# Ranks ahead of the addition of sums, the copy of packed numbers behind the addition of rows, and the packed numbers in bank 6

**Trace summary.** The page is one execution under the profiler, slowest core; times in us unless marked ns, Lnnn a source line. Parts: engine busy times, 40 slices in busy tenths (PEclk is TensorE's granted clock), DMA queues, the critical chain, the costliest instruction groups (busy, mean ns, idle before and its releaser), DMA issues.

```text
span 2452.4 us, 72325 instructions
## 1 busy us (share of the span) xinstructions
PE 2122.7 (87%) x23228; PEld 1901.2 (78%) x23228; DVE 1691.3 (69%) x4536; ACT 1120.0 (46%) x2379; POOL 1696.4 (69%) x1654
## 2 busy tenths in 40 slices
PE   2256899999999559999999999999999999999998
PEld 1244777787778458888888888888888888888885
DVE  8866777787778766666666666666666666666662
ACT  0004778887888443333333333333333333333332
POOL 5376777777777136777777777777777777777771
PEclk7567999999999769999999999999999999999999
DMA  2001111111111032333333333333333333333332
GB/s 71 1 18 30 26 27 28 28 27 26 27 28 26 5 88 59 72 72 71 72 71 71 71 71 71 71 71 71 71 71 71 71 71 71 71 71 72 71 72 35
DMA packets 348839, 134.22 MB, mean 55 GB/s; under 512 B 306125, under 2 KB 323379, under 8 KB 348707
## 3 DMA queue, kind: packets, MB, share of 16 engines
q1 hardware_dynamic: 298308, 80.80, 14.8%
q0 software_dynamic: 50400, 51.71, 12.4%
HBM read 124.84 MB, written 7.51 MB: 54 GB/s over the span
## 4 chain that ended last, share of the span: by engine, by line
PE 71%; DVE 10%; issue 8%; POOL 7%; DVEq 3%; DMA 1%; ACT 0%; SPq 0%; POOLq 0%; PEld 0%; PEldq 0%; ACTq 0%
PE psum L1705 16%; PE psum L1653 14%; PE psum L1719 10%; PE psum L1523 8%; POOL rows L646 6%; PE psum L1554 6%; PE psum L1663 4%; PE psum L1644 4%; PE psum L1685 2%; PE psum L1544 2%; DVEq L1106 2%; DVE acc L1102 1%; PE psum L1674 1%; PE psum L1490 1%; PE psum L1534 1%
## 5 line engine op out<-in xcount | busy, mean ns | idle before, releaser
L646 POOL DMA_INDIRECT rows<-a_rows,idx x1127 | 1116.4, 991 | 422.6 <-issue 318.8
L646 POOL DMA_INDIRECT rows<-g_rows,idx x448 | 467.1, 1043 | 154.5 <-issue 136.2
L1294 ACT ACTIVATE hT<-psum 128x392 bf16<-128x392 f32 x1120 | 497.6, 501 | 137.4 <-PE psum L1554 128.0
L1523 PE MATMUL psum<-work,hT 128*128 128x192 bf16 x3430 | 447.8, 249 | 0.3 <-ACT hT L1294 0.3
L1705 PE MATMUL psum<-edge_index,H 128*128 128x192 bf16 x4802 | 429.3, 246 | 3.4 <-DVE H L1067 3.4
L1347 ACT ACTIVATE eoT<-psum 128x512 f32<-128x512 f32 x392 | 213.8, 602 | 417.5 <-PE psum L1644 417.5
L1705 PEld LDWEIGHTS psum<-edge_index,H 128*128 128x128 bf16 x4802 | 398.0, 99 | 4.0 <-DVE H L1067 3.4
L1554 PE MATMUL psum<-Z,one_lo 128*128 128x392 f16 x1120 | 360.4, 344 | 26.9 <-DVE Z L908 26.8
L1653 PE MATMUL psum<-wb,eoT 128*128 128x64 f32 x3136 | 376.0, 273 | 0.0
L1523 PEld LDWEIGHTS psum<-work,hT 128*128 128x128 bf16 x3430 | 318.3, 99 | 71.3 <-issue 4.7
L1653 PEld LDWEIGHTS psum<-wb,eoT 128*128 128x128 f32 x3136 | 367.3, 193 | 0.1
(11 more groups left out here) (272 smaller groups left out, 2013.6 us busy)
## 6 DMA issues: line engine op xcount, KB each, us to landing
work<-in_edge_attr_dram SPq DMA_DIRECT2D x390, 128.0 KB
rows<-a_rows,idx POOLq DMA_INDIRECT x1127
Z<-slot_code SPq DMA_DIRECT2D x49, 160.0 KB
rows<-g_rows,idx POOLq DMA_INDIRECT x448
Z<-slot_code SPq DMA_DIRECT2D x49, 128.0 KB
idx<-src_by_tile SPq DMA_DIRECT2D x203, 4.0 KB
wb<-b_rows SPq DMA_DIRECT2D x196, 16.0 KB, 2.0
g_rows<-Y SPq DMA_DIRECT2D x1, 1600.0 KB, 8.9
```

Of the source, the lines that this page charges most:

```text
L646: pool.indirect_dma_start(out=rows[:, k, t, :], out_offset=None, in_=table, in_offset=bass.IndirectOffsetOnAxis(ap=idx[:, k, t:t + 1], axis=0)
L1294: nc.scalar.activation(counts[:, j % 2, :, t * SLOTS:(t + 1) * SLOTS], psum[:, t % 4, 0:KEYS].rearrange("p (h m) -> p h m", m=SLOTS), ACT.Copy
L1523: ins = TT.matmul(psum[:, 4 + (j + 1) % 2, 0:NPART * D], counts[:, (j + 1) % 2, h, :], gtab[:, h, :, :].rearrange("p k d -> p (k d)"), sta ...
```

**Starting point.**

| what | value |
|---|---|
| time, median of 3 | 2452.9 us (2452.65 to 2453.93) |
| time of the profiled execution | 2454.14 us, span 2452.4 us |
| PE busy | 2122.7 us (87%) |
| DVE busy | 1691.3 us (69%) |
| POOL busy | 1696.4 us (69%) |
| ACT busy | 1120.0 us (46%) |
| chain that ended last | PE 71%, DVE 10%, issue 8%, POOL 7%, DVEq 3% |
| L646 POOL, gathers of the message passes, x1127 | 1116.4 us busy, 991 ns each, 422.6 us idle before them, 318.8 us of it issue |

**Computes.**

```python
h = jnp.maximum(_layernorm(x, axis=-1), 0.0)
source_x = jnp.take(h, src, axis=0)
target_x = jnp.take(h, dst, axis=0)
message_in = jnp.concatenate((source_x, target_x, edge_attr_64), axis=1)
message_x = jnp.dot(relu(jnp.dot(message_in, msg_W1) + msg_b1), msg_W2) + msg_b2
agg = jax.ops.segment_sum(message_x, dst, num_segments=6250)
update_in = jnp.concatenate((agg, h), axis=1)
x = x + jnp.dot(relu(jnp.dot(update_in, upd_W1) + upd_b1), upd_W2) + upd_b2
```

**Modification.** On VectorE the ranks (`edges_to_slots`) are formed ahead of the addition of sums and not behind it, and the packed numbers are copied (`copy_packed`) behind the addition of rows of that step, ahead of `slots_to_edges`, and not behind the addition of sums. The packed numbers are written to bank 6, which the spreading, the third pick and the returned rows use too, so TensorE gets three new waits: the packing waits until the slot numbers of the group before are copied and the returned rows of it are built, and the third pick waits for the copy of the packed numbers.

```diff
--- before.py
+++ after.py
@@ -1056,7 +1056,7 @@
                     def copy_packed(i, g):
                         n = 2 * (r * NIT + i) + g
                         dve.wait_ge(packed, n + 1)
-                        V.tensor_copy(slot_col[:, g, :], psum[:, 4, W:W + BINS]).then_inc(packed_copied, 1)
+                        V.tensor_copy(slot_col[:, g, :], psum[:, 6, 0:BINS]).then_inc(packed_copied, 1)
 
                     def picks(i, g):
                         n = 2 * (r * NIT + i) + g
@@ -1115,16 +1115,16 @@
                             elif not last:
                                 build_rows(i + 1, 0)
                         elif not last:
+                            if k == 1:
+                                copy_packed(i + 1, 1)
+                            elif not before_last:
+                                copy_packed(i + 2, 0)
                             slots_to_edges(i + 1, k // 2)
-                        add_sums(i, k, b0)
                         if k == 0 and not last:
                             edges_to_slots(i + 1, 1)
-                        elif k == 1 and not last:
-                            copy_packed(i + 1, 1)
                         elif k == 2 and not last and not before_last:
                             edges_to_slots(i + 2, 0)
-                        elif k == 3 and not last and not before_last:
-                            copy_packed(i + 2, 0)
+                        add_sums(i, k, b0)
 
                     dve.wait_ge(counts_reset[1], r + 1)
                     dve.sem_inc(s_turn[2], 1)
@@ -1670,8 +1670,12 @@
                 def pack_slots(i, g):
                     n = 2 * (r * NIT + i) + g
                     pe.wait_ge(ranked, n + 1)
+                    if not opening(i, g):
+                        pe.wait_ge(slot_src_copied, 2 * n)
+                    if not (isinstance(i, int) and i == 0):
+                        pe.wait_ge(rows_built, pieces_of(i, 0) if g else pieces_of(i - 1, 1))
                     for t in range(GTS[g]):
-                        ins = TT.matmul(psum[:, 4, W:W + BINS], rank_oh[:, g, t, :], bin_src[:, g, t, :],
+                        ins = TT.matmul(psum[:, 6, 0:BINS], rank_oh[:, g, t, :], bin_src[:, g, t, :],
                                         start=(t == 0), stop=(t == GTS[g] - 1))
                     ins.then_inc(packed, 1)
 
@@ -1686,7 +1690,7 @@
                                             wide(slot_col[:, g, b:b + 1], 1, P), ident16[:, :], start=True, stop=True)
                         ins.then_inc(slot_src_done, 1)
 
-                def pick_rows(i, g, u):
+                def pick_rows(i, g, u, next_packed=True):
                     n = 2 * (r * NIT + i) + g
                     pe.wait_ge(pick_ready, n + 1)
                     if not opening(i, g) and u < 3:
@@ -1696,6 +1700,8 @@
                             pe.wait_ge(rows_built, pieces_of(i, g) - len(earlier) + freed[0] + 1)
                     if u in (1, 2):
                         pe.wait_ge(slot_src_copied, 2 * n + u)
+                        if u == 2 and next_packed:
+                            pe.wait_ge(packed_copied, n + 2)
                     elif u == 3:
                         pe.wait_ge(picked_copied, 4 * n + 1)
                     elif not opening(i, g):
@@ -1740,7 +1746,7 @@
                     elif k == 2 and not last:
                         return_rows(i + 1, 0)
                     elif not last:
-                        pick_rows(i + 1, k // 2, 2)
+                        pick_rows(i + 1, k // 2, 2, k == 1 or not before_last)
                         pick_rows(i + 1, k // 2, 3)
                     sum_messages(i, k)
```

**Estimate beforehand.** GpSimd was to become the limit: of gains of 93 us for TensorE and 61 us for GpSimd the smaller counts, with a few us for gathers early today, so 2452.9 - 62 = 2391 us, between 2376 and 2410.

**Effect.** Change in run time: -0.89%.

The kernel takes 2431.0 us (2427.8 to 2433.8, 4 runs) against 2452.8 us before: a ratio of 0.9911, 95% interval 0.9894 to 0.9928. It is 22 us faster, where 62 us were forecast, and lies above the forecast's range. The profiled execution took 2427.8 us, with a span of 2426.0 us.

The account below looks back on a forecast made before the run.

Parts of the forecast that it names:

- its two waits: TensorE, 1000 to 2400 us: 52.6 us before the spreading for the copy, 40.4 us before the packing for the ranks.
- what TensorE gains: Message passes: earlier copy and ranks save TensorE about 87 us between 1000 and 2400 us, 93 us over 49 turns.
- that GpSimd becomes the limit: Message passes: GpSimd, issuing 1056 gathers between 1000 and 2400 us, limits the kernel once TensorE gains about 87 us.
- the step that took all 57.0 us of those waits: GpSimd's index-load waits, 1000 to 2400 us, released by TensorE's sums: all counted as gain, 61 us over 49 turns.
- that a gather stays as long as it was: GpSimd's gathers in the passes: the 61 us gain was summed with no allowance for a changed gather length.
- The strongest way to a slower kernel: Copy behind the addition of rows: gathers 1.5 us late in two steps delay the third pick; 59 us more, 2512 us.

**Why the prediction was wrong.**

The main cause: freed of its two waits, TensorE overtakes GpSimd, and the gathers that GpSimd issues, 23 a turn without a break, set the time. That they would was forecast; the forecast put the limit too low. With two gathers a turn left out the change was worth 84.3 us (2449.8 us without it, 2365.5 us with it); with all 23 it is worth 22 us, and VectorE waits 135.3 us for gathered rows between 1000 and 2350 us, against 5.5 us with the two gathers left out.

Right: what TensorE gains. The prediction summed 93 us over the passes (87 us between 1000 and 2400 us) from the waits for the copy of the packed numbers and for the ranks. With two gathers a turn left out 84.3 us came, and TensorE had no wait around bank 6 there. In the changed kernel's own trace 2.6 us are left of the 93.0 us of such waits that the kernel before had between 1000 and 2400 us.

Right: that GpSimd becomes the limit. Its waits for an index load fall from 57.0 us to 4.3 us between 1000 and 2400 us, and the chain goes from 71% TensorE to 38% GpSimd.

Wrong: the step that took all 57.0 us of those waits, 61 us over the passes, as time that GpSimd could recover. In the trace of the kernel before GpSimd has a gap ahead of each gather even when it waits for nothing: 298.7 us over 980 gathers, 0.305 us each. The 57.0 us belong to 76 gathers, and the wait holds that gap too: 76 x 0.305 = 23 us of it stay. Only 34 us were waits, 36 us over the 49 turns. The profile after shows just that: the idle time ahead of the gathers of the passes went from 422.6 to 387.7 us, 34.9 us less.

Wrong: that a gather stays as long as it was, which the sum took without saying so. The 1127 gathers went from 991 to 1000 ns in the mean, 10.4 us in sum. Both terms set right, the forecast of 2391 us becomes 2391 + 25 + 10 = 2426 us; the profiled execution took 2427.8 us, and the median is 2431.0 us. Two of the four executions lie near 2428 us and two near 2434 us; the latter have no trace, so those 6 us are open.

The move of the ranks is what costs the second term. With the ranks put back behind the addition of sums, and the copy left early in bank 6, the kernel took 2414.2 us, and the gathers are back at 989 ns. TensorE then waits 56.7 us for the ranks between 1000 and 2350 us; that wait lies on the path, as gathers hold only 2.1% of the chain in this stretch (55.4% with the whole change), but GpSimd issues without a break and has no wait left to give up. So the early copy with the new bank brings 38 us, and the move of the ranks gives 17 us of them back, of which longer gathers are 12.8 us by the traces.

Not the cause: the copy's place behind the addition of rows. TensorE waits 39.2 us for it ahead of the third pick, but with the copy put ahead of that addition the kernel took 2425.3 us, and the stall turned up as 47.4 us of waits ahead of the packing. A wait for a gather was passed on along VectorE's order to what stood next in it. The strongest way to a slower kernel that the prediction named, gathers 1.5 us late in two steps of a turn and the third pick waiting for them, 2512 us, did not come as a time. The lateness came: VectorE's 143.9 us of waits for gathered rows between 1000 and 2400 us are some 3.1 us a turn. But only 39.2 us reached the third pick, and these waits come from GpSimd's pace and do not add to it.

Not the cause of the longer gathers: TensorE's clock. The granted clock was 0.98 in eight of the thirteen 100 us windows between 1000 and 2300 us of the changed kernel, and 1.00 in all of them with the early copy alone. With the copy ahead of the addition of rows it was 1.00 in all of them too, and there the gathers still took 1123.1 us and the kernel 2425.3 us.

**What to carry to other kernels.**

Before a wait in a profile is counted as time to be won, take off the gap that the engine has ahead of every such instruction anyway; the pitch of the instructions that wait for nothing (here 0.99 + 0.30 us) gives an engine's floor better than its waits do. When the leading engine is to be sped up by more than the next one's slack, try the parts of the change one by one, and look at what each does to the engine that then leads: here the early copy alone took 2414.2 us and the whole change 2431.0 us. Leaving out a little of the new leader's work, in the kernel before and in the changed one, tells what a change would be worth without that limit.

**What the runs showed of the hardware.**

A gather's length goes with what VectorE is doing when it starts. From the traces between 960 and 2360 us, gathers sorted by the VectorE line that ran 0.1 us behind their start (count, mean us, and sum over 0.944 us in us):

```
VectorE line                       before            changed           early copy alone
none                               461 0.944  -0.2   313 0.943  -0.2   333 0.944  -0.1
L1067 compare, fp16 to bf16        137 1.121  24.3   186 1.083  25.9   186 1.080  25.4
L867  one-hot, two SBUF inputs      46 1.388  20.4   115 1.111  19.2    92 0.948   0.4
L1052 ranks, two SBUF inputs        19 1.083   2.6    63 1.170  14.3    92 1.174  21.1
L1095 add, one input in PSUM       137 0.959   2.1    98 0.944   0.0    96 0.945   0.1
L1076 compare, fp16 to bf16        138 0.951   1.0   180 0.954   1.9   142 0.946   0.3
```

The three lines L1067, L867 and L1052 hold 47.3 us of extra time before, 59.4 us with the change and 46.9 us with the early copy alone, which follows the rise and fall of the gathers' sum over the whole passes (1116.4, 1126.8, 1114.0 us).

What counts within a line is who began first, and how much of VectorE's instruction is left. In these three traces 917 gathers began at least 0.05 us into an instruction of L1067, L867, L1052 or L1076 with over 0.12 us of it left; every one of them ended 0.81 to 0.86 us behind the end of that instruction. Of L867 the kernel before had 0.56 us left in the mean, hence 1.38 us; under L1076 gathers found only 0.13 to 0.28 us left, so it shows little. A gather that began together with L867 or ahead of it stayed at 0.94 us, and that is 90 of the 92 with the early copy alone. L1095, with up to 0.64 us left, shows no such tie: 0.94 to 1.04 us.

Which gathers start inside these lines is a matter of how the two engines' orders fall beside each other. The move of the ranks shifted both shares: with the ranks ahead of the addition of sums L867 has 19.2 us of extra time and L1052 14.3 us, with the ranks behind it 0.4 and 21.1 us. No run took one of these lines away, so that the overlap is the cause is read from the traces, gather by gather, and not shown by a run.

The Trainium skill, page "SBUF — State Buffer", section "Who interferes with whom", states that a VectorE instruction with two inputs in SBUF contends with a GpSimd instruction that reads SBUF, that one in a two-port mode contends with GpSimd in general, and that one with at most one SBUF input outside those modes does not. The traces agree for L867 and L1052, of the first kind, and for L1095, of the third. L1067 and L1076 have one tensor input each and follow the same 0.81 to 0.86 us as L867 and L1052; in which mode they ran no row tells.
